# Triangle update on one core: the contraction result kept channel by channel

## The diff under test

`tri` now keeps the order of the banks in SBUF, channel by channel: column `c * 128 + i` in place of `i * 32 + c`. A copy of a bank is then contiguous; six of eight are made by ScalarE and two by VectorE (banks 2 and 5). The squares are written back into their PSUM bank (those of bank 0 into SBUF). In place of a reduction within each bank and additions of the results, whole banks are added: the squares on VectorE, the plain values on VectorE (three additions) and then GpSimd (four), and the 512 columns that are left are folded in two halving additions. A block to be transposed takes every 32nd column of `tri`, so it holds four rows `i` that lie 32 apart; the host reorders the rows of the input so that these are the rows that belong together, and puts the output back in order. Some constants, the place where `gated` writes and the order in which the reciprocals are stored follow the new order.

```diff
-POOL_E = 6
-PARTS = E_BANKS - POOL_E + 1
+COPY_DVE = (2, 5)
+COPIES_ACT = E_BANKS - len(COPY_DVE)
+ADDS = E_BANKS - 1
+PLAIN_DVE = 3
+PLAIN_POOL = ADDS - PLAIN_DVE
...
+ROWS = [GROUPS * (t % GP) + t // GP for t in range(N)]
...
-        tri = y[:, :].rearrange("j (i c) -> j i c", c=C)
+        tri = y[:, :]
+        tri_blocks = tri.rearrange("j (r b) -> j r b", b=M)
...
-        tri_sq = of_sums(2, BANK)
-        part_sq = of_sums(E_BANKS, N)
-        acc = of_sums(N, CE)
-        part = of_sums(PARTS, N)
+        acc = of_sums(2, BANK)
+        acc_half = of_sums(2, BANK // 2)
         tot = of_sums(6, N)
...
             def add_banks(L, e):
 
-                pool.wait_ge(s_tri_copy, E_BANKS * L + e + 1)
-                if e >= 2:
-                    pool.wait_ge(s_acc, (POOL_E - 1) * L + e - 1)
-                so_far = tri[:, :, 0:CE] if e == 1 else acc[:, :, :]
-                nc.gpsimd.tensor_tensor(acc[:, :, :], so_far, tri[:, :, CE * e:CE * (e + 1)], ALU.add).then_inc(s_acc, 1)
+                if e in COPY_DVE:
+                    pool.wait_ge(s_tri_copy_dve, len(COPY_DVE) * L + COPY_DVE.index(e) + 1)
+                else:
+                    pool.wait_ge(s_tri_copy, act_copies(L, e + 1))
+                if e == PLAIN_DVE + 1:
+                    pool.wait_ge(s_acc_dve, PLAIN_DVE * (L + 1))
+                else:
+                    pool.wait_ge(s_acc_pool, PLAIN_POOL * L + e - PLAIN_DVE - 1)
+                nc.gpsimd.tensor_tensor(acc[:, 0, :], acc[:, 0, :], tri[:, step_cols(e)], ALU.add).then_inc(s_acc_pool, 1)
...
-                for e in range(1, POOL_E):
+                for e in range(PLAIN_DVE + 1, E_BANKS):
...
             def tri_to_channels(L, k):
                 if k == 0:
-                    pe.wait_ge(s_tri_copy, E_BANKS * (L + 1))
-                    pe.wait_ge(s_tri_sq, E_BANKS * (L + 1))
+                    pe.wait_ge(s_tri_copy, COPIES_ACT * (L + 1))
+                    pe.wait_ge(s_tri_copy_dve, len(COPY_DVE) * (L + 1))
+                    pe.wait_ge(s_acc_sq, ADDS * L + 1)
                 if k >= 2:
                     pe.wait_ge(s_u, STEPS * L + k - 1)
                 for i in range(B):
                     m = B * k + i
-                    mm = nc.tensor.transpose(ps[:, T_BANK + k % 2, N * i:N * (i + 1)],
-                                             tri[:, PG * m:PG * (m + 1), :].rearrange("j i c -> j (i c)"), ident)
+                    mm = nc.tensor.transpose(ps[:, T_BANK + k % 2, N * i:N * (i + 1)], tri_blocks[:, :, m], ident)
                 mm.then_inc(s_t3, 1)
...
-            def tri_bank(L, e):
+            def tri_copy(L, e):
                 act.wait_ge(s_tri, E_BANKS * L + e + 1)
-                nc.scalar.activation(tri[:, :, CE * e:CE * (e + 1)].rearrange("j i c -> j c i"),
-                                     ps[:, e, :].rearrange("j (c i) -> j c i", c=CE), ACT.Copy).then_inc(s_tri_copy, 1)
-                if e >= 2:
-                    act.wait_ge(s_part_sq, E_BANKS * L + e - 1)
-                nc.scalar.activation(tri_sq[:, e % 2, :], ps[:, e, :], ACT.Square).then_inc(s_tri_sq, 1)
+                nc.scalar.activation(tri[:, step_cols(e)], ps[:, e, :], ACT.Copy).then_inc(s_tri_copy, 1)
+
+            def tri_square(L, e):
+
+                if e in COPY_DVE:
+                    act.wait_ge(s_tri_copy_dve, len(COPY_DVE) * L + COPY_DVE.index(e) + 1)
+                else:
+                    act.wait_ge(s_tri_copy, act_copies(L, e + 1))
+                squares = acc[:, 1, :] if e == 0 else ps[:, e, :]
+                nc.scalar.activation(squares, ps[:, e, :], ACT.Square).then_inc(s_tri_sq, 1)
...
-                    tri_bank(L, e)
+                    if e not in COPY_DVE:
+                        tri_copy(L, e)
+                    tri_square(L, e)
...
-                dst = ab[:, :, p[0]:p[-1] + 1].rearrange("q w (n b) -> q n b w", b=2)
+                dst = ab[:, :, g::GROUPS].rearrange("q w (n b) -> q n b w", b=2)
...
-            def bank_square_sums(L, e):
+            def tri_copy(L, e):
+                dve.wait_ge(s_tri, E_BANKS * L + e + 1)
+                nc.vector.tensor_copy(tri[:, step_cols(e)], ps[:, e, :]).then_inc(s_tri_copy_dve, 1)
+
+            def add_squares(L, e):
+
                 dve.wait_ge(s_tri_sq, E_BANKS * L + e + 1)
-                nc.vector.tensor_reduce(part_sq[:, e, :], tri_sq[:, e % 2, :].rearrange("j (c i) -> j i c", c=CE), AX.X,
-                                        ALU.add).then_inc(s_part_sq, 1)
-
-            def add_square_sums(L, e):
-
-                dve.wait_ge(s_part_sq, E_BANKS * L + e + 1)
                 if e >= 2:
-                    dve.wait_ge(s_tot_sq, (E_BANKS - 1) * L + e - 1)
-                so_far = part_sq[:, 0, :] if e == 1 else tot[:, 1, :]
-                nc.vector.tensor_tensor(tot[:, 1, :], so_far, part_sq[:, e, :], ALU.add).then_inc(s_tot_sq, 1)
-
-            def add_sums(L, i):
-
-                dve.wait_ge(s_part, PARTS * L + i + 1)
-                if i >= 2:
-                    dve.wait_ge(s_tot, (PARTS - 1) * L + i - 1)
-                so_far = part[:, 0, :] if i == 1 else tot[:, 0, :]
-                nc.vector.tensor_tensor(tot[:, 0, :], so_far, part[:, i, :], ALU.add).then_inc(s_tot, 1)
+                    dve.wait_ge(s_acc_sq, ADDS * L + e - 1)
+                nc.vector.tensor_tensor(acc[:, 1, :], acc[:, 1, :], ps[:, e, :], ALU.add).then_inc(s_acc_sq, 1)
+
+            def add_plain(L, e):
+
+                if e in COPY_DVE:
+                    dve.wait_ge(s_tri_copy_dve, len(COPY_DVE) * L + COPY_DVE.index(e) + 1)
+                else:
+                    dve.wait_ge(s_tri_copy, act_copies(L, e + 1))
+                if e >= 2:
+                    dve.wait_ge(s_acc_dve, PLAIN_DVE * L + e - 1)
+                so_far = tri[:, 0:BANK] if e == 1 else acc[:, 0, :]
+                nc.vector.tensor_tensor(acc[:, 0, :], so_far, tri[:, step_cols(e)], ALU.add).then_inc(s_acc_dve, 1)
 
             def tri_sums(L):
-                last = E_BANKS - 1
-                for e in range(E_BANKS):
-                    if e >= POOL_E:
-                        dve.wait_ge(s_tri_copy, E_BANKS * L + e + 1)
-                        nc.vector.tensor_reduce(part[:, e - POOL_E, :], tri[:, :, CE * e:CE * (e + 1)], AX.X,
-                                                ALU.add).then_inc(s_part, 1)
-                    if e >= 2:
-                        add_square_sums(L, e - 1)
-                    bank_square_sums(L, e)
-
-                dve.wait_ge(s_acc, (POOL_E - 1) * (L + 1))
-                nc.vector.tensor_reduce(part[:, PARTS - 1, :], acc[:, :, :], AX.X, ALU.add).then_inc(s_part, 1)
-                for i in range(1, PARTS - 1):
-                    add_sums(L, i)
-                add_square_sums(L, last)
-                add_sums(L, PARTS - 1)
-                dve.wait_ge(s_tot, (PARTS - 1) * (L + 1))
+                for e in range(1, E_BANKS):
+                    if e + 1 in COPY_DVE:
+                        tri_copy(L, e + 1)
+                    add_squares(L, e)
+                    if e <= PLAIN_DVE:
+                        add_plain(L, e)
+
+                dve.wait_ge(s_acc_pool, PLAIN_POOL * (L + 1))
+                dve.wait_ge(s_acc_sq, ADDS * (L + 1))
+                nc.vector.tensor_tensor(acc_half[:, :, :], acc[:, :, 0:BANK // 2], acc[:, :, BANK // 2:BANK],
+                                        ALU.add).then_inc(s_acc_half, 1)
+                dve.wait_ge(s_acc_half, L + 1)
+                nc.vector.tensor_tensor(tot[:, 0:2, :], acc_half[:, :, 0:N], acc_half[:, :, N:2 * N], ALU.add).then_inc(s_tot, 1)
+                dve.wait_ge(s_tot, L + 1)
                 nc.vector.tensor_tensor(tot[:, 2, :], tot[:, 0, :], tot[:, 0, :], ALU.mult).then_inc(s_mean2, 1)
...
-                first = P1 * RSTD_FIRST
-                for i in (slice(0, first), slice(first, N)):
-                    nc.vector.reciprocal(tot[:, 5, i], tot[:, 4, i]).then_inc(s_trstd, 1)
+                first = B * RSTD_FIRST
+                by_position = tot[:, 5, :].rearrange("j (b m) -> j m b", m=PG)
+                for b in (slice(0, first), slice(first, M)):
+                    nc.vector.reciprocal(by_position[:, :, b], tot[:, 4, :].rearrange("j (m b) -> j m b", m=PG)[:, :, b]
+                                         ).then_inc(s_trstd, 1)
...
-        "x": np.ascontiguousarray(x[0].transpose(1, 0, 2)).reshape(N, M, N),
-        "xc": np.ascontiguousarray(x[0].reshape(M, PG, N, C).transpose(1, 3, 0, 2)).reshape(N, M * N),
+        "x": np.ascontiguousarray(x[0][ROWS].transpose(1, 0, 2)).reshape(N, M, N),
+        "xc": np.ascontiguousarray(x[0][ROWS].reshape(M, PG, N, C).transpose(1, 3, 0, 2)).reshape(N, M * N),
```

More of the change, by code:

```diff
@@ L99, in dve_results, with act_copies @@
     return STEPS * L + n - pool_results(L, n)
+def act_copies(L, n):
+    return COPIES_ACT * L + sum(e not in COPY_DVE for e in range(n))
 def last_group(k):
@@ L205, in build @@
```

(14 more changed lines are left out.)

## What the kernel has to compute

```python
x = x + layer(_gn(x))                  # _gn: normalise each channel over all positions

zn = _layer_norm(z, ln_in_g, ln_in_b)  # over the 32 channels
a = sigmoid(zn @ W_ag + b_ag) * (zn @ W_ap + b_ap)
b = sigmoid(zn @ W_bg + b_bg) * (zn @ W_bp + b_bp)
g = sigmoid(zn @ W_g + b_g)
tri = einsum('...ikc,...jkc->...ijc', a, b)
out = g * (_layer_norm(tri, ln_out_g, ln_out_b) @ W_z + b_z)
```

## Where the time went without the edit

| what | value |
|---|---|
| median of 3 runs | 152.55 us (152.26 to 153.76) |
| profiled execution, its own time | 153.11 us |
| its span in the trace | 151.3 us |
| busy: TensorE (PE) / VectorE (DVE) | 110.2 us (73%) / 122.0 us (81%) |
| busy: ScalarE (ACT) / GpSimd (POOL) | 97.0 us (64%) / 110.2 us (73%) |
| chain that ended last, by engine | DVE 52%, ACT 18%, PE 13% |
| of it: scattered copy of a bank (ACT L512) / its square (ACT L516) | 7% / 3% |
| of it: reduction of the squares (DVE L622) / adding its results (DVE L631) | 3% / 2% |

### One profiled run, no edit

How to read it: one execution, slowest core, us unless ns; L and a number is a source line. 1 busy time by engine, 2 the same in 40 slices (tenths; PEclk the granted TensorE clock), 3 DMA queues, 4 the chain that set the end, 5 groups by cost and what they waited for, 6 DMA issues and landing times.

```text
span 151.3 us, 2282 instructions
## 1 busy us (share of the span) xinstructions
PE 110.2 (73%) x752; PEld 92.9 (61%) x752; DVE 122.0 (81%) x222; ACT 97.0 (64%) x184; POOL 110.2 (73%) x115
## 2 busy tenths in 40 slices
PE   0544994989996960999952699299999693399920
PEld 0424993447775950999941699146776692398920
DVE  0595289889996599969998449979999389997993
ACT  3010379989998999334651148998999899645300
POOL 4874978699999999048950844869999998607760
PEclk9999999699999999569999559869999999569996
DMA  5999005879000000000000000888300000000554
GB/s 123 354 353 356 3 0 120 187 161 95 0 0 6 0 0 0 0 0 4 0 0 0 0 0 4 139 194 186 38 0 2 4 0 0 0 4 0 203 188 164
DMA packets 20695, 10.93 MB, mean 72 GB/s; under 512 B 17323, under 2 KB 17579, under 8 KB 20684
## 3 DMA queue, kind: packets, MB, share of 16 engines
q1 hardware_dynamic: 20352, 10.49, 26.9%
q10 hardware_dynamic: 332, 0.30, 0.8%
HBM read 4.50 MB, written 2.10 MB: 44 GB/s over the span
## 4 chain that ended last, share of the span: by engine, by line
DVE 52%; ACT 18%; PE 13%; issue 7%; DMA 4%; POOL 3%; SPq 1%; DVEq 0%; POOLq 0%
DVE ab L618 20%; PE ps L392 7%; ACT y L512 7%; DVE ps L682 6%; DVE ss L599 5%; DVE bn L574 4%; DVE zn L608 4%; DMA xt<-in_xc 4%; DVE zt L622 3%; ACT zt L516 3%; POOL zn L324 2%; ACT sig L507 2%; DVE zt L631 2%; ACT hl L501 2%; PE ps L427 2%
## 5 line engine op out<-in xcount | busy, mean ns | idle before, releaser
L406 PE MATMUL ps<-w_pair,zt 128*128 128x320 f16 x256 | 39.2, 315 | 6.2 <-DMA zt<-hl 4.9
L406 PEld LDWEIGHTS ps<-w_pair,zt 128*128 128x128 f16 x256 | 25.5, 102 | 19.7 <-issue 8.8
L618 DVE TENSOR_TENSOR ab<-ps,sig 128x256 f32<-128x256 f32 x64 | 34.7, 610 | 2.0 <-ACT sig L507 1.9
L507 ACT ACTIVATE sig<-ps 128x384 f32<-128x384 f32 x64 | 30.7, 491 | 3.4 <-PE ps L406 0.8
L324 POOL TENSOR_TENSOR zn<-sig,zt 128x512 f32<-128x512 f32 x16 | 16.5, 1049 | 13.7 <-DVE zt L673 11.7
L291 POOL TENSOR_TENSOR hl<-zn,hl 128x496 f16<-128x496 f32 x16 | 17.9, 1132 | 8.5 <-ACT hl L501 8.5
L392 PE MATMUL ps<-cst,y 128*128 128x128 f32 x128 | 20.1, 334 | 3.4 <-DVE y L594 3.4
L392 PEld LDWEIGHTS ps<-cst,y 128*128 128x128 f32 x128 | 19.7, 248 | 3.5 <-issue 1.8
L622 DVE TENSOR_REDUCE zt<-zt 128x128 f32<-128x512 f32 x16 | 16.9, 1054 | 6.2 <-ACT zt L516 6.2
L308 POOL TENSOR_TENSOR xa<-xa,gb 128x512 f32<-128x512 f32 x16 | 20.4, 1275 | 1.3
L302 POOL TENSOR_TENSOR gb<-sig,b_out 128x512 f32<-128x512 f32 x16 | 20.4, 1278 | 0.0
(11 more groups left out here) (63 smaller groups left out, 151.0 us busy)
## 6 DMA issues: line engine op xcount, KB each, us to landing
xt<-in_xc SPq DMA_DIRECT2D x8, 256.0 KB, 5.5
xa<-in_x SPq DMA_DIRECT2D x8, 256.0 KB, 7.3
out<-xa SPq DMA_DIRECT2D x8, 256.0 KB, 2.0
zt<-hl SPq DMA_TRANSPOSE x16, 2.8
cst<-in_consts ACTq DMA_DIRECT2D x1, 131.0 KB, 4.8
raw<-in_weights ACTq DMA_DIRECT2D x1, 100.0 KB
cst<-in_consts ACTq DMA_DIRECT2D x1, 64.0 KB, 5.1
```

Source lines behind the costliest of these rows:

```text
L406: mm = nc.tensor.matmul(ps[:, pj_bank(g) + i, 0:2 * PROJ], zt[:, p // 2, :], w_pair[:, L, part].rearrange("r b w -> r (b w)"), start=(part ...
L507: nc.scalar.activation(sig[:, p[0]:p[-1] + 1, :].rearrange("q (n b) w -> q n b w", b=2), src[:, :, :, 0:GATES], ACT.Sigmoid).then_inc(s_si ...
L618: nc.vector.tensor_tensor(dst, src[:, :, :, GATES:PROJ], gate, ALU.mult).then_inc(s_ab, 1)
```

## Expected

ScalarE was taken to set the pace between the last contraction product and the first output gate. Scaling 3.3 us earlier in both layers, 6.6 us together, gave 145.9 us, 8 times in 10 between 143.6 and 148.6.

## On the chip

Run time went down by 3.2%.

The changed kernel takes 148.62 us (median of 4 runs, 147.25 to 150.13) where the kernel before takes 153.04 us (4 runs, 152.26 to 153.76): a ratio of 0.968 with a 95% interval of 0.962 to 0.974, so 3.2% faster. The forecast was 145.9 us with a range up to 148.6. Ratios are formed from undisturbed executions alone, which leaves out 150.13 us here and leaves one execution (149.49 us) of the kernel before with contiguous copies alone, too few for a ratio. The direction came as forecast; about two thirds of the forecast gain arrived, and the median lies at the upper edge of the range.

The account below looks back on a forecast made before the run.

Parts of the forecast that it names:

- the copy: ScalarE, each layer: a contiguous bank copy from PSUM costs 0.60 instead of 1.07 us; two of eight go to VectorE.
- GpSimd's four additions and the folding: Before the first gate scaling: four GpSimd bank additions take 5.5 us, then two folding additions 0.7 and 0.4 us.
- the tails: Behind the first gate scaling of each layer: the gate steps, one after the other, keep their length.
- the start of GpSimd's additions: GpSimd's bank additions can start only after VectorE's third plain addition, estimated at 54.7 us.
- the forecast 3.3 us a layer: First gate scaling on GpSimd starts at 63.2 us, 3.3 us earlier, in both layers: 6.6 us.
- the last square: ScalarE at 1.1 to 1.2 us a bank: last square near 58 us, its VectorE addition near 58.8.
- the 1.83 us: From the sum on VectorE to the first gate scaling on GpSimd: 1.83 us, forecast to stay.
- the rival: TensorE's transposes, reading every 32nd element, grow fourfold from 6.0 us a layer: about 156 us; slower by over 1%: 0.03.

## Afterwards

### Why the prediction came out as it did

**Main cause.** The kernel became faster because the stretch from the first contraction product to the first gate scaling shrank from 18.53 to 16.67 us in layer 0 and from 18.41 to 16.31 in layer 1; all other stretches kept their length within 0.04 us. Contiguous copies let ScalarE's last square of layer 0 end at 59.15 us instead of 60.34, and adding whole banks shortened the work behind it: from that square to the line that squares the sum over the channels were 4.30 us before (VectorE's reductions and their additions, up to 64.64), and are 3.43 us after, set by GpSimd's four additions up to 61.36 and VectorE's folding up to 62.58. Neither part alone did it, as far as the runs show. The changed kernel with its six ScalarE copies scattered again took 0.996 (0.991 to 1.001) of the time before, so the bank additions without them gained 1% at most. The kernel before, given contiguous copies alone, ran its scaling at 17.22 and 18.41 us in the execution that was traced, because the squares then waited for VectorE's reductions; its four times, 149.49 to 153.08 us, lie too far apart to say what the copies alone are worth. Together the two gave 0.968.

**Held: the copy.** The forecast was 0.60 us for a contiguous copy of a bank; it measured 595 ns, where the scattered ones of layer 0 took 1.07 to 1.13 us. That ScalarE with these copies set the pace held only in part: in the traced execution with contiguous copies and nothing else changed, VectorE's reductions took the pace over.

**Held: GpSimd's four additions and the folding.** For GpSimd's four bank additions the forecast was 5.5 us and the measurement 5.52; for VectorE's two folding additions behind them, 0.7 and 0.4 us against 0.69 and 0.42.

**Held: the tails.** The forecast let all that follows the first gate scaling keep its length. From the first scaling of layer 1 to the end of the span are 14.31 us, 14.30 before.

**Failed: the start of GpSimd's additions.** The forecast put the first of them at 54.7 us, behind the third of VectorE's additions of plain values (as opposed to squares). It came at 55.84: counted from the first product 7.89 us, where 54.7 - 47.94 = 6.76 were forecast, 1.13 us late, and 1.14 in layer 1. This is the term that was mis-sized, and it is most of the gap between the forecast 3.3 us a layer and the measured 1.86 and 2.10. Of it 0.49 us come from VectorE and GpSimd keeping each other out: VectorE's second plain addition, both operands in SBUF, took 1.17 us instead of 0.68 beside GpSimd's addition to `x`, itself 1.63 instead of 1.28. With GpSimd's last gated bias (one product and one addition to `x`) moved behind its bank additions, VectorE's addition took 0.69 us and GpSimd started at 7.41. The Trainium skill, page "SBUF — State Buffer", section "Who interferes with whom", says that a VectorE instruction with two SBUF inputs contends with a GpSimd instruction that reads SBUF; the trace agrees, with 1.17 us instead of 0.68. With one operand of VectorE's additions taken from PSUM both engines were back at their own durations, 1.48 us for two additions beside GpSimd's 1.28.

The other 0.64 us lie in VectorE's order of work: it stood idle for 3.04 us until TensorE had filled the first bank that it copies (bank 2, at 50.93 us), and then had seven instructions, 0.60 us from start to start but for the one above, to get through before GpSimd could start. The forecast counted the copy of bank 5 among them; that copy stands behind the third plain addition, at 55.62 us, and the copy of bank 2 is the one ahead. The forecast does not itemise its 54.7, so which of these instructions it left out is not known. With the plain additions moved forward and read from PSUM, and the square root for the deviation (the root) moved ahead of ScalarE's third copy of transposed blocks, GpSimd started at 6.21 us, the scaling came at 14.83 us, and the kernel took 145.94 us. With the root moved alone these were 7.90, 16.32 and 148.82 us. How much of the gain is the order and how much the missing exclusion was not measured apart in that run.

**Missed, without effect on the time: the last square.** The forecast had it near 58 us and VectorE's addition of it near 58.8. The square ended at 59.15 and the addition at 59.88, as ScalarE stood idle for 1.86 us until VectorE had copied bank 5. GpSimd's additions ended later still, at 61.36, so this cost nothing here; with two of GpSimd's four additions left out and the root moved ahead, the last addition of squares was what the folding waited for, and the scaling came at 14.90 and 14.60 us.

**Missed, and smaller: a second way to the root.** The forecast let the square root follow the variance at once, so that the 1.83 us from the sum to the first scaling stay; in layer 0 they became 2.04, which is 0.21 of the 1.44 us by which this layer fell short of the forecast. In the profiled execution the root started there 0.40 us after the variance, behind ScalarE's third copy of transposed blocks, which waited for TensorE at half clock. With ScalarE's copies scattered again this wait was 1.30 us, one reason why that kernel lost the gain.

**Did not come: the rival.** Slow transposes, by a read of every 32nd column, were the way to 156 us. They took 6.0 us in layer 0 before and after, 330 ns each.

### What to carry to other kernels

Where a change removes work from one engine, list the queue of the next engine in order, with each start, and not only the sum of its durations: here VectorE's order of work, with a wait at its head, ate 0.64 us of the forecast gain in layer 0, and much the same in layer 1. Additions of SBUF with SBUF on VectorE are to be kept away from GpSimd's work, or given one operand in PSUM. Moving the GpSimd work elsewhere only helps if no such addition stands there: with GpSimd's last gated bias moved behind its bank additions, the first folding addition rose from 0.69 to 1.74 us, the scaling came at 17.83 us, and the kernel was 0.8% faster than before where the changed one is 3.2%. Two remedies that each look sufficient may gain little unless they come together, so run each part alone.

### What the runs showed that had not been expected

In these traces VectorE and GpSimd kept each other out for whole instructions. In the kernel before with contiguous copies alone, an addition of 128 columns on VectorE, 0.29 us by itself, stood 1.39 us beside a GpSimd addition of 1.27 us, and the reductions, which have one SBUF input, kept to 1.02 to 1.06 us, beside GpSimd's work or not. The trace of the kernel before already had such a row, beside GpSimd's bank additions:

```profile
59.37 1.34 DVE L631 TENSOR_TENSOR zt<-zt 128x128 f32<-128x128 f32 x1
```

A step of 32 float32 columns (128 bytes) cost ScalarE's copies nearly double, a mean of 1.10 us against 0.60, and the products of TensorE's transposes nothing, 330 ns in both orders; the weight loads beside them grew from a mean of 176 to 202 ns, without lengthening the products. The Trainium skill, page "SBUF — State Buffer", section "Door 1: The DMA port swizzle", speaks of 16-byte lines in SBUF with a penalty for each access that crosses to a new one; ScalarE's copies agree with 1.10 us against 0.60, and the products of the transposes do not, with 330 ns in both orders.

TensorE's clock differed between two layers of one execution. The windows of the changed kernel over the first transposes of layer 0 and layer 1 (us, busy us of PE, PEld, DVE, ACT, POOL, granted clock):

```profile
58.50:60.60 2.10, 2.00 (x9) 1.77 (x10) 0.95 (x2) 1.22 (x3) 1.81 (x3) 0.50 0.00 0
127.40:128.70 1.30, 1.16 (x8) 0.97 (x8) 0.87 (x2) 1.10 (x3) 1.20 (x1) 1.00 0.00 0
```

After the same 3.24 us of idle TensorE, eight transposes took 1.97 us at half of the full clock (1.2 GHz) in layer 0 and 1.16 us at full clock (2.4 GHz) in layer 1; only in layer 0 did this reach the root. With the root moved alone the same 3.24 us stood ahead of the transposes of layer 0, and they took 1.16 us. With ScalarE's copies scattered TensorE stood idle for 5.0 us, and both layers paid 1.97 us.
